# A transformer block with routed experts: slots from running counts in place of one-hot tables, contiguous tile loads, gathered results, loops written out

## The chip, the cores and the metric

One core of a Trainium2 chip runs the whole kernel. The metric is device microseconds of one execution. Three runs of the kernel before took 1058.29 us in the median, from 1054.02 to 1061.53.

## The reference, cut to what matters

The input `x` holds 32 sequences of 256 positions with 128 features. A small product of a condition vector gives each sequence shifts, scales and gates.

1. `h = layernorm(x) * (1 + ca) + sa`.
2. The attention walks over positions 64 to 255 one by one. Position i attends over the last 64 outputs and itself, so each output depends on the ones before: a scan. `v` then goes through `tanh(v) * h + h`, a layer norm, a gate and a residual, which gives a new `x`.
3. `h2 = layernorm(x) * (1 + cb) + sb`. A router takes the two best of eight experts for each of the 8192 tokens: `logits = h2 @ router_w + router_b`, `top_k(logits, 2)`, a softmax over the two.
4. `y = relu(h2 @ W1[e] + b1[e]) @ W2[e] + b2[e]` for the two experts `e` of a token, weighted and summed, then gated and added to `x`.

Everything is float32. The kernel computes an expert only for tokens that chose it, in tiles of 128 token rows.

## The kernel before, in words

**Blocks and scan steps.** The 256 positions are 16 blocks of 16 positions. A block has 32 x 16 = 512 tokens, in four groups of 128 rows. Blocks 0 to 3 are the first window; a scan step s (0 to 11) computes the attention values of block s + 4 from the 64 positions before. All engines follow one schedule written in ticks: 21 ticks a step (`TICKS`). At tick 1 TensorE weighs the old window (`cross_scores`, `weigh_old`, lines 927 to 944). At ticks 2 to 17 VectorE solves 16 small dependent steps (`step_mix`, line 1436), each of which needs an exponential of ScalarE (`step_exp`, L761). At tick 18 the values go out (`values_cols`, `values_rows`), the scores of the next step are made (`scores`, L923) and VectorE finds their maximum (`window_max`, from L1388). ScalarE copies the new values to `v_rows` (L752), SyncE stores them into the ring of rows in SBUF (`store_values`, L420) and passes the word on when they have landed (`rows_stored`, L453). The next `weigh_old` (L942) waits for that word.

**Epilogue.** In step s the epilogue of block s + 3 runs beside the scan: transposing back (`y_to_rows`, L865), two layer norms, whose reciprocal roots GpSimd makes (`rstd_of`, L614 to L619), the modulated `h2_row` (L1219), the logits (L907) and the choice of two experts (`route_a`, `route_b`, from L1239). Blocks 0 to 2 have this alone, before the first scan step, and block 15 has it alone after the last. `normalise` (L717) stands at ticks 10 to 13 of ScalarE's order and waits for the second `rstd_of`.

**Routing by chunk.** The 16 blocks form four chunks (6, 4, 3 and 3 blocks). After the last block of a chunk `route(n)` (PE line 968, DVE line 1274) ranks the tokens of each expert with a triangular matrix, gives each token a slot, and turns the slots into a list of token rows by tile with one-hot products on TensorE (L979, from L1326, L1328 and L1333). All engines stand at this point. The result is `take_row` and `give_row`, a row number for each place of a tile, and `experts`, the expert of each tile.

**Tiles.** There are 162 tiles in all. A tile is gathered from `h2_dram` by an indirect DMA of GpSimd (`gather`, L632), transposed (`tile_transpose`, L987), multiplied by the expert's W1 (`tile_hidden`, L994; SyncE loads the 256 KB of W1 for each tile, L470), passed through ReLU (L773), multiplied by W2 (`tile_output`, L1002 and L1003), and scattered to `y_dram` in token order by a second indirect DMA (`scatter`, L640). It is taken at one tick and goes through the five stages in the next ticks, each engine having it at a fixed place in its order. Steps 3 to 9 take 14 tiles each, from tick 0 on, steps 10 and 11 take 16 each, and 32 follow in a tail after block 15. The steps 0 to 2 have none.

**Results.** SyncE loads both results of a block contiguously (`load_results`, L441), VectorE combines them (`combine`, L1374 to L1381), SyncE stores them (L448). Blocks 0 to 9 are combined in steps 7 to 11, blocks 10 to 15 in and after the tail.

**Loops.** TensorE, ScalarE and VectorE run the steps of a segment (0 to 2, 3 to 6, 7 to 9, 10 and 11) in a hardware loop; GpSimd's and SyncE's orders are written out.

## Time and profile before

| what | value |
|---|---|
| median of three runs | 1058.29 us |
| the profiled execution's own time | 1057.15 us |
| its span | 1055.2 us |
| granted clock of TensorE, mean | 0.768 |
| TensorE busy | 696.9 us, 66% |
| VectorE busy | 687.7 us, 65% |
| ScalarE busy | 431.6 us, 41% |
| GpSimd busy | 431.6 us, 41% |
| DMA traffic | 95.85 MB, mean 91 GB/s |

The span runs from the first to the last instruction; 2 us lie outside. No engine is busy all the time, so the shares alone don't tell what bounds the kernel. The stretches differ: 0 to 101.6 us load and normalise the input, 101.6 to 168.4 are the epilogues of blocks 0 to 2, 168.4 to 903.1 the twelve scan steps with three routings between them, 903.1 to 943.4 the last epilogue and routing, and the rest is the tail and the last results. The clock is near full only where tiles are worked on.

### The profile page before, as it was taken

Reading aid. Unit: us, or ns where it says so; the run is one execution under the profiler, and the core shown is the slowest. Engines: PE = TensorE matmul, PEld = TensorE weight load, DVE = VectorE, ACT = ScalarE, POOL = GpSimd, SP = SyncE. Lnnn points to the kernel's source line nnn. Section 1 sums busy time; section 2 is a strip of 40 time slices with the busy share of each in tenths; the row PEclk is TensorE's granted clock in tenths of the full one; section 3 lists DMA queues with packets and bytes.
Section 4 is the critical chain, followed back from the end, with each engine's and each line's share of the span. In section 5 each row is a group of like instructions: output and inputs, shape, how many; then the busy total and the mean of one; then the engine's idle time right before and its main releaser. Section 6 shows DMA issues by size and latency. Waiting matters only on the chain. (4 is left out here: it accounts for less than half of the span.)

```text
span 1055.2 us, 27835 instructions
## 1 busy us (share of the span) xinstructions
PE 696.9 (66%) x8150; PEld 651.4 (62%) x8151; DVE 687.7 (65%) x3289; ACT 431.6 (41%) x1482; POOL 431.6 (41%) x572
## 2 busy tenths in 40 slices
PE   2236114335358988888896797979669898249970
PEld 2125113325257878888786697979659788249960
DVE  5592447888887586757677587877866868450034
ACT  0341222232310756556470282828307556206740
POOL 7490110010001746546450473736236564117770
PEclk8558556575665999889896697969859989659995
DMA  9930000000001424344330553536134463116663
GB/s 174 149 100 1 10 10 12 11 10 20 4 16 38 145 87 130 100 107 124 89 94 13 138 162 100 156 106 165 47 93 132 130 164 109 25 41 173 181 164 103
DMA packets 92277, 95.85 MB, mean 91 GB/s; under 512 B 11665, under 2 KB 65361, under 8 KB 92178
## 3 DMA queue, kind: packets, MB, share of 16 engines
q1 hardware_dynamic: 79474, 72.49, 27.2%
q0 software_dynamic: 10624, 21.26, 7.7%
q10 hardware_dynamic: 2080, 1.05, 0.4%
q8 instruction: 30, 0.49, 0.2%
q14 instruction: 69, 0.57, 0.2%
HBM read 72.59 MB, written 19.01 MB: 87 GB/s over the span
## 5 line engine op out<-in xcount | busy, mean ns | idle before, releaser
L632 POOL DMA_INDIRECT xg<-h_dram,take_row x162 | 158.3, 977 | 209.0 <-DVE give_row L1361 148.6
L640 POOL DMA_INDIRECT y_dram<-y_out,give_row x162 | 165.4, 1021 | 120.8 <-ACT y_out L780 82.5
L773 ACT ACTIVATE hid<-ps_h,b_sb 128x128 f32<-128x128 f32 x648 | 185.6, 375 | 0.9 <-issue 0.3
L994 PE MATMUL ps_h<-x_T,w_cur 128*128 128x128 f32 x1296 | 176.2, 280 | 8.6 <-ACT hid L773 8.6
L1002 PE MATMUL ps_y<-w_sb,hid 128*128 x1296 | 174.0, 277 | 8.1 <-ACT y_out L780 6.6
L994 PEld LDWEIGHTS ps_h<-x_T,w_cur 128*128 128x128 f32 x1296 | 160.8, 194 | 18.8 <-issue 17.5
L1002 PEld LDWEIGHTS ps_y<-w_sb,hid 128*128 128x128 f32 x1296 | 158.5, 193 | 10.5 <-issue 10.5
L767 ACT ACTIVATE x_T<-ps_x 128x128 f32<-128x128 f32 x162 | 44.6, 276 | 173.4 <-PE ps_x L987 160.8
L614 POOL TENSOR_TENSOR rstd<-mv,eps_t 128x4 f32<-128x4 f32 x32 | 6.6, 207 | 239.4 <-DVE mv L1184 181.9
L1442 DVE SCALAR_TENSOR_TENSOR prod<-wgt,cross 128x1 f32<-128x1 f32 (+3 forms) x192 | 33.5, 174 | 104.7 <-ACT wgt L761 101.1
L761 ACT ACTIVATE wgt<-cross 128x1 f32<-128x1 f32 (+3 forms) x192 | 61.9, 322 | 83.3 <-DVE cross L1456 44.9
L942 PE MATMUL ps_wide<-ring_rows,prob_T 32*32 32x128 f32 x1536 | 70.5, 359 | 23.8 <-SPq L453 19.0
L901 PE MATMUL ps_epi<-ident,h_row 128*128 128x128 f32 x64 | 13.2, 343 | 103.8 <-DVE h_row L1219 103.8
L942 PEld LDWEIGHTS ps_wide<-ring_rows,prob_T 32*32 32x32 f32 x1536 | 64.1, 146 | 27.9 <-issue 26.1
L1374 DVE TENSOR_SCALAR yc<-yc,g_all 128x128 f32<-128x128 f32 x64 | 18.0, 306 | 91.3 <-DMA yc<-y_dram 91.0
L780 ACT ACTIVATE y_out<-ps_y 128x128 f32<-128x128 f32 x162 | 45.2, 279 | 75.1 <-PE ps_y L1003 74.1
L901 PEld LDWEIGHTS ps_epi<-ident,h_row 128*128 128x128 f32 x64 | 9.2, 174 | 107.6 <-DVE h_row L1219 107.6
L979 PE MATMUL ps_epi<-v_rows,o_rows 128*128 128x56 f32 (+2 forms) x256 | 55.8, 414 | 28.3 <-DVE v_rows L1333 28.3
L1444 DVE TENSOR_TENSOR prod<-cross,wgt 128x16 f32<-128x16 f32 (+3 forms) x192 | 73.4, 382 | 0.1
L979 PEld LDWEIGHTS ps_epi<-v_rows,o_rows 128*128 128x128 f32 x256 | 55.2, 331 | 29.2 <-DVE v_rows L1333 29.2
L1003 PE MATMUL ps_y<-b_sb,ones 128*128 x324 | 62.9, 276 | 0.0
L1451 DVE TENSOR_REDUCE col<-prod 128x16 f32<-128x16 f32 (+3 forms) x192 | 56.2, 293 | 0.0
(226 smaller groups left out, 1419.1 us busy)
## 6 DMA issues: line engine op xcount, KB each, us to landing
w_cur<-in_L_ffn_W_dram SPq DMA_DIRECT2D x162, 256.0 KB
yc<-y_dram SPq DMA_DIRECT2D x32, 256.0 KB
x_sb<-in_L_attn_feature_dram SPq DMA_DIRECT2D x32, 128.0 KB, 10.0
h_dram<-h_row SPq DMA_DIRECT2D x16, 256.0 KB
out_dram<-yc SPq DMA_DIRECT2D x64, 64.0 KB
ring_rows<-v_rows SPq DMA_DIRECT2D x48, 64.0 KB
xg<-h_dram,take_row POOLq DMA_INDIRECT x162, 3.3
y_dram<-y_out,give_row POOLq DMA_INDIRECT x162, 2.6
```

The lines of the kernel that those rows point to most:

```text
L632: pool.indirect_dma_start(xg[:, q, :], None, h2_dram[0:TOK * (blk0 + nb), :], bass.IndirectOffsetOnAxis(take_row[:, tile0 + n:tile0 + n + ...
L640: pool.indirect_dma_start(y_dram, bass.IndirectOffsetOnAxis(give_row[:, tile0 + n:tile0 + n + 1], 0), y_out[:, q, :], None).then_inc(s_giv ...
L761: act.activation(wgt[:, j, 0:j + 1], cross[:, 0:j + 1, j], ACT.Exp, scale=-1.0, bias=neg_max[:, j:j + 1]).then_inc(s_e, 1)
L773: m = act.activation(hid[:, i % 2, f, :], ps_h[:, i % 2, 128 * f:128 * (f + 1)], ACT.Relu, bias=b1_sb[:, e, f:f + 1])
L780: act.activation(y_out[:, i % RING, :], ps_y[:, 0:128], ACT.Copy).then_inc(s_yo, 1)
L942: m = pe.matmul(ps_wide[quad, D * b8:D * (b8 + 1)], prob_T[quad, b8, k, :], ring_rows[quad, k, b8, :], start=(k == 0), stop=(k == 1))
L979: pe.matmul(ps_epi[:, 0:nt], oh_lo[q % 2][:, c, r, :], oh_hi[q % 2][:, c, r, 0:nt], start=(m == 2 * t0), stop=(m == 2 * (t0 + nr) - 1)).th ...
L994: m = pe.matmul(ps_h[:, i % 2, 128 * f:128 * (f + 1)], w1_cur[:, i % WRING, 128 * f:128 * (f + 1)], x_T[:, i % 2, :], start=True, stop=True)
L1002: pe.matmul(ps_y[:, 0:128], hid[:, i % 2, f, :], w2_sb[:, e, f, :], start=(f == 0), stop=False)
L1003: pe.matmul(ps_y[:, 0:128], ones[:, :], b2_sb[:, e, :], start=False, stop=True).then_inc(s_y, 1)
L1444: dve.tensor_tensor(prod[:, 0:TB, 0:j + 1], cross[:, 0:j + 1, 0:TB].rearrange("p l i -> p i l"), wgt[:, j, 0:j + 1].unsqueeze(1).to_broadc ...
L1451: dve.tensor_reduce(col[:, 0:TB], prod[:, 0:TB, 0:j + 1], AX.X, ALU.add).then_inc(s_sum, 1)
```

## The change

- **Slots at once.** After each block, VectorE adds its tokens to a running count by expert (`picks`), TensorE ranks them (`rank`), and VectorE writes each token's slot in an expert's region of `xs_dram` (`slots_of`). The four `route` calls and their one-hot products are gone.
- **Rows scattered.** GpSimd scatters the eight 128-row groups of a block (two choices, four groups) to their slots straight from `h2_rows`, now double-buffered. After the last block of a chunk it also writes zero rows behind each of the eight experts' regions. The store of `h2_row` by SyncE is gone.
- **Tiles contiguous.** SyncE loads each tile from one row number (`x_row`) and stores each result tile to `y_dram` at a fixed place. GpSimd no longer takes part in a tile.
- **Results gathered.** GpSimd gathers a block's results with eight indirect DMAs by `y_slots`, in place of SyncE's two contiguous loads.
- **Tables.** 19 small VectorE operations per chunk, placed among the epilogue of the next block.
- **Six chunks** (4, 4, 3, 2, 2 and 1 blocks), 170 tiles: 5 at the end of step 1, then 9, 9, 8, 8 + 4, 12, 12, 11 + 4, 13, 14 + 4 and 10 in steps 2 to 11, 9 + 2 beside block 15, and 36 in the tail. "+ 4" are tiles of the next chunk, at ticks 17 to 20.
- **Loops written out** on TensorE, ScalarE and VectorE.

```diff
-CHUNKS = ((0, 6, 56), (6, 4, 42), (10, 3, 32), (13, 3, 32))
+CHUNKS = ((0, 4), (4, 4), (8, 3), (11, 2), (13, 2), (15, 1))
+TILE_TICKS = {
+    0: ((1, 16, 5), (2, 0, 9), (3, 0, 9), (4, 0, 8), (5, 0, 8)),
+    1: ((5, 17, 4), (6, 0, 12), (7, 0, 12), (8, 0, 11)),
+    2: ((8, 17, 4), (9, 0, 13), (10, 0, 14)),
+    3: ((10, 17, 4), (11, 0, 10), (12, 0, 9)),
+    4: ((12, 19, 2), (13, 0, 21)),
+    5: ((13, 21, 15),),
+}
+COMBINE = {6: (0, 1), 7: (2, 3), 9: (4, 5), 10: (6, 7), 11: (8, 9), 12: (10,), 13: (11, 12, 13, 14)}
+REST = (15,)
...
+            def load_tile(i):
+                n, q = TILE_CHUNK[i], i % RING
+                if i == TILE0[n]:
+                    sp.wait_ge(s_tabs, n + 1)
...
+                if i >= RING:
+                    sp.wait_ge(s_xTp, i - RING + 1)
+                row = sp.value_load(x_row[0:1, i:i + 1], min_val=0, max_val=NROWS - 128)
+                sp.dma_start(xg[:, q, :], xs_dram[bass.ds(row, 128), :]).then_inc(s_xg[q], 16)
...
+            def store_tile(i):
+                q = i % RING
+                sp.wait_ge(s_yo, i + 1 + SEED2)
+                sp.dma_start(y_dram[128 * i:128 * (i + 1), :], y_out[:, q, :]).then_inc(s_give[q], 16)
...
+            def scatter(blk):
+                b = blk % 2
+                pool.wait_ge(s_h2r, blk + 1)
+                pool.wait_ge(s_slot, blk + 1)
+                for k in range(2):
+                    for g in range(G):
+                        at = slots[:, k, G * blk + g:G * blk + g + 1]
+                        pool.indirect_dma_start(xs_dram, bass.IndirectOffsetOnAxis(at, 0), h2_rows[:, b, g, :], None
+                                                ).then_inc(s_sc[b], 16)
+            def fill(n_th):
+                for e in range(E):
+                    pool.indirect_dma_start(xs_dram, bass.IndirectOffsetOnAxis(fill_at[:, e:e + 1], 0), zeros[:, :],
+                                            None).then_inc(s_fill, 16)
...
+            for blk in range(NSLOT - 1):
+                rstd_of(2 * blk + 1)
+                if blk:
+                    dispatch(blk - 1)
+                rstd_of(2 * blk + 2)
+            for s in range(FINAL + 1):
+                blk = s + NSLOT - 1
+                rstd_of(2 * blk + 1)
+                dispatch(blk - 1)
+                if len(COMBINE.get(s, ())) > 1:
+                    gather(COMBINE[s][1])
+                rstd_of(2 * blk + 2)
+                if s < FINAL and COMBINE.get(s + 1):
+                    gather(COMBINE[s + 1][0])
+            dispatch(NBLK - 1)
+            for blk in COMBINE[FINAL + 1] + REST:
+                gather(blk)
...
             def y_to_rows(blk):
                 pe.wait_ge(s_yT, blk + 1 + SEED)
+                if blk:
+                    pe.wait_ge(s_slot, blk)
...
-            def route(n):
-                blk0, nb, nt = CHUNKS[n]
...
+            def rank(blk):
+                pe.wait_ge(s_pick, blk + 1)
+                at = ps_epi[:, 0:E * (G + 1)].rearrange("p (e g) -> p e g", e=E)
+                pe.matmul(at, ones[:, :], cum[:, :, :], start=True, stop=False)
+                pe.matmul(at[:, :, 0:G], lower[:, :], ext[:, :, 1:G + 1], start=False, stop=True
+                          ).then_inc(s_rank, 1)
...
             for blk in range(NSLOT - 1):
                 body(None, blk, False)
             for s in range(FINAL):
                 body(s, s + NSLOT - 1, True)
             body(FINAL, NBLK - 1, False)
             body(FINAL + 1, None, False)
```

`dispatch(blk)` is `scatter(blk)`, with `fill` behind it where the block ends a chunk. `gather(blk)` waits until the chunk's result tiles have landed and the buffer is free, and issues eight indirect DMAs.

## Rows read from the trace of the kernel before

**Rows 1.** Stretches: us, then busy (x) of PE, PEld, DVE, ACT, POOL; PEclk, DMA share, GB/s.
```profile
124.90:146.30 21.40, 4.10 (x16) 3.21 (x16) 10.04 (x51) 4.58 (x11) 3.10 (x8) 0.50 0.04 12
212.80:257.90 45.10, 19.33 (x367) 17.41 (x367) 38.00 (x197) 12.52 (x35) 3.11 (x8) 0.63 0.06 12
304.10:336.60 32.50, 21.91 (x100) 21.44 (x100) 26.01 (x71) 1.23 (x4) 0.00 (x0) 0.59 0.06 9
449.00:505.40 56.40, 48.69 (x643) 46.30 (x641) 38.80 (x198) 32.49 (x119) 31.19 (x36) 0.90 0.39 108
560.80:584.70 23.90, 14.59 (x68) 14.25 (x68) 18.15 (x60) 1.27 (x4) 0.00 (x0) 0.60 0.07 12
585.20:647.80 62.60, 54.06 (x641) 49.87 (x641) 44.72 (x229) 33.22 (x118) 36.85 (x42) 0.80 0.50 139
759.50:779.50 20.00, 11.63 (x55) 11.22 (x53) 14.34 (x53) 1.25 (x4) 0.00 (x0) 0.59 0.08 13
842.50:903.10 60.60, 51.74 (x685) 48.98 (x686) 44.51 (x229) 36.29 (x132) 30.96 (x36) 0.94 0.47 124
943.40:1031.30 87.90, 71.94 (x608) 70.71 (x608) 10.56 (x49) 49.31 (x192) 65.63 (x64) 0.93 0.61 169
```

**Rows 2.** Timeline around the start of step 5: start, us, instruction, idle before and releaser.
```profile
450.08 2.73 SPq L420 DMA_DIRECT2D ring_rows<-v_rows  x4
...
454.12 0.28 ACT L767 ACTIVATE x_T<-ps_x 128x128 f32<-128x128 f32 x1 [4.06 <-issue]
454.73 5.96 PEld L942 LDWEIGHTS ps_wide<-ring_rows,prob_T 32*32 32x32 f32 x128 [3.43 <-issue]
...
461.75 0.16 DVE L1442 SCALAR_TENSOR_TENSOR prod<-wgt,cross 128x2 f32<-128x2 f32 x1 [5.92 <-ACT wgt L761]
```

**Rows 3.** Chain that ended last, two tiles of the tail: start, us, what.
```profile
971.48 0.89 PE ps_h L994 x8
...
973.60 0.89 PE ps_h L994 x8
```

**Rows 4.** POOL's timeline at the end of the tail.
```profile
1027.59 0.97 POOL L640 DMA_INDIRECT y_dram<-y_out,give_row  x1 [0.30 <-issue]
```

**Rows 5.** POOL's timeline in the epilogue of block 1, both reciprocal roots.
```profile
129.75 0.20 POOL L619 TENSOR_TENSOR nmr<-nmean,rstd 128x4 f32<-128x4 f32 x1
133.81 0.20 POOL L614 TENSOR_TENSOR rstd<-mv,eps_t 128x4 f32<-128x4 f32 x1 [3.86 <-DVE mv L1210]
...
135.32 0.20 POOL L619 TENSOR_TENSOR nmr<-nmean,rstd 128x4 f32<-128x4 f32 x1
```

**Rows 6.** POOL's and ACT's timeline in step 1, which has no tiles.
```profile
217.64 0.20 POOL L619 TENSOR_TENSOR nmr<-nmean,rstd 128x4 f32<-128x4 f32 x1
...
233.36 0.49 ACT L717 ACTIVATE z_sb<-x_sb,nmr,rstd 128x128 f32 x1 [0.60 <-POOL nmr L619]
```

**Rows 7.** POOL's and ACT's timeline in step 4, which has 14 tiles.
```profile
398.63 0.20 POOL L619 TENSOR_TENSOR nmr<-nmean,rstd 128x4 f32<-128x4 f32 x1
...
421.68 0.48 ACT L717 ACTIVATE z_sb<-x_sb,nmr,rstd 128x128 f32 x1
```

**Rows 8.** Groups by line, exponentials: busy us, mean ns, idle before and releasers.
```profile
L761 ACT ACTIVATE wgt<-cross 128x1 f32<-128x1 f32 (+3 forms) x192 | 61.9, 322 | 83.3 <-DVE cross L1456 44.9 <-DVE cross L1434 37.2
```

**Rows 9.** DVE's timeline at the start of step 8.
```profile
647.82 0.71 DVE L1407 STREAM_TRANSPOSE prob_T<-score 128x512 f32<-128x512 f32 x1 [1.75 <-issue]
```

**Rows 10.** PE's timeline in step 7, the first pass of its loop.
```profile
591.15 2.74 PE L942 MATMUL ps_wide<-ring_rows,prob_T 32*32 32x128 f32 x42
595.67 4.63 PE L942 MATMUL ps_wide<-ring_rows,prob_T 32*32 32x128 f32 x86 [1.78 <-issue]
```

**Rows 11.** DVE's and SP's timeline where the tail begins.
```profile
943.25 0.19 DVE L1361 TENSOR_TENSOR give_row<-z_sb 128x32 uint32<-128x32 f32 x1
...
944.47 2.23 SPq L470 DMA_DIRECT2D w_cur<-in_L_ffn_W_dram  x4
```

**Rows 12.** DVE's timeline, the last block's combine.
```profile
1046.76 0.87 DVE L1374 TENSOR_SCALAR yc<-yc,g_all 128x128 f32<-128x128 f32 x4 [3.20 <-DMA yc<-y_dram]
```

726 lines of the change are left out of this document (333 added, 393 removed).

## The prediction

> **What bounds the kernel now.** I read the stretches first, because no engine is busy for more than two thirds of the span. [rows 1] show four kinds of time. An epilogue block alone takes 21.4 us with every engine mostly idle: a chain of short waits. A scan step without tiles takes 45.1 us, with VectorE busy for 38. A scan step with 14 tiles takes 56.4 us, with TensorE busy for 48.7. And after each chunk comes a routing of 32.5, 23.9 and 20.0 us in which GpSimd does nothing at all. The step after the second routing takes 62.6 us instead of 56.4.
>
> The timeline of a step's start comes next [rows 2]. SyncE issues the four stores of `v_rows` from 450.08 on, which takes 2.73 us, and only at 454.73, when they have landed, does TensorE begin the 6 us of `weigh_old`. The second tile's transposition stands behind it, ScalarE's next exponential behind that tile, and so VectorE idles for 5.92 us until 461.75. Whatever is late by less than that at a step's start costs nothing.
>
> In the tail a tile costs TensorE 2.12 us [rows 3]. GpSimd's two indirect DMAs per tile take 1.27 us each: 0.97 busy and 0.30 between two [rows 4]. That is 2.5 us for a tile, so GpSimd bounds the end of the tail, and its last scatter is issued at 1027.59.
>
> **The change part by part**, against the profiled execution's own 1057.15 us (span 1055.2), which is 1.1 us below the median of 1058.29.
>
> *Routings inside the scan* go: 32.5 + 23.9 + 20.0 = 76.4 us less [rows 1]. The slow restart goes with them, 62.6 − 56.4 = 6 us less (I count the clear one only).
>
> *Tiles in the scan.* Before, a step with 14 tiles costs 56.4 − 45.1 = 11.3 us over an empty one and one with 16 tiles 60.6 − 45.1 = 15.5 [rows 1]: 7 × 11.3 + 2 × 15.5 = 110 us. After, ten steps have tiles from tick 0. The stall of 5.92 us at the first tick is there with any number of tiles [rows 2], so 8 or 9 tiles save only the later ticks. I take 9.3 us for the four steps with 8 or 9 and 10.5 for the six with 10 to 14: 100 us. 10 us less.
>
> *GpSimd's bunches.* A block's scatter is 8 indirect DMAs, 8 × 1.27 = 10.2 us; the zero rows of a chunk and the gather of a block are 8 more each. They stand between the two reciprocal roots of an epilogue, and ScalarE's `normalise` waits for the second, with the exponentials of the scan queued behind it. The room is in the trace. In block 1 the first root ends at 129.95 and the second at 135.52 [rows 5]. With 10.2 us between them and 1.7 us for the second root, it ends at 142.9 or so: 7.5 us late, in blocks 1 and 2, on a serial path. Block 0 has no scatter before it. In step 1 the room is from 217.84 to 233.36 [rows 6]: 15.5 us. Sixteen DMAs (20.4) and the root (1.7) take 22.1, and the chain starts 2.5 us later (next part): 9 us late. In a step with tiles the room is 421.68 − 398.83 = 22.9 us [rows 7], so 8 DMAs cost nothing and 16 are about 3 us late with that shift. Where the second eight are a gather, VectorE's combine at the middle of the step waits for the landing as well. Step by step I take 3 (step 5), 2 (6), 5.5 (7), 3 (8), 2 (9), 16 (10, which has 24 DMAs) and 8 (11, where the gather of block 8 waits for tiles of that same step): 39.5 us, with step 1 48.5.
>
> *Slots.* Each block adds `picks` (2 operations), a rank on TensorE and `slots_of` (4 or 5 operations), some 2 to 2.5 us in all, and `y_to_rows` waits for them. In blocks 1 and 2 nothing hides this: 2 us each. In the steps it lies in the 5.92 us stall of [rows 2]; steps 0 and 1, whose stall is shorter, pay 3 us in all. The 19 table operations lie beside the scan's small steps and cost 2 us over all chunks beyond the bunches that cover them. Blocks: 2 × (7.5 + 2) = 19 us more. Steps: 5 more.
>
> *Tiles at ticks 17 to 20* (end of steps 1, 5, 8 and 10). Their products stand before the next step's `y_to_rows` and `cross_scores` on TensorE. SyncE's load for them waits for a product at tick 21, and its stores of `v_rows`, 2.73 us of issue and 2 us of landing, are queued behind that wait. With some 2 us for each of the two products that then stand before `weigh_old`, and the stores' 4.7 us behind them, it starts about 6.5 us later than in [rows 2], four times: 26 us. If TensorE ran ahead it would be 0; if the stall of [rows 2] were added whole it would be 12 each.
>
> *Loops written out.* ScalarE idles 4.06 us at the loop's end [rows 2], but what its first exponentials of a step wait for is VectorE's `cross` of L1434, 37.2 us in all [rows 8], so I gain nothing there. VectorE loses 1.75 us at the start of step 8 [rows 9] and about as much in two other steps: 5 us less. Against this, the first pass of step 7's loop shows TensorE standing 1.78 us in the middle of `weigh_old` with no wait of the program, and 9.2 us for `weigh_old` from end to end instead of 6.2 [rows 2, 10]. Written out, every step is a first pass. It may cost nothing or 3 us in each of ten steps. Step 7 also had the restart and the loads of two blocks' results, so I take a value near the lower end, 3 us in all.
> The Trainium skill (Runtime: NRT & Kernel Launch, Instruction fetch mechanics) says that sequential fetch is mostly hidden and that a taken branch is what stalls, which is why kernels prefer unrolling. By that rule the loop ends would be paid today and this term would be a gain. The gap in the middle of `weigh_old` [rows 10] speaks against half of it.
>
> *The last epilogue.* Before, 903.1 to 943.4 for epilogue and routing [rows 1]: 40.3 us. After, a routing of about 20 us goes, the bunch of 16 DMAs moves the second root by 20.4 + 1.7 − 5.6 = 16.5 us (5.6 as in [rows 5]), and slots take 2.5: 39.3 us. 1 less. Nine tiles run beside it and are hidden.
>
> *The tail.* Before, from 943.4 to the end of the span: 111.8 us. After, 38 tiles: 37 × 2.12 = 78.4, 2 us at the low clock at its start. After the last tile's transposition come four more ticks (8.7), SyncE's stores of that tile and of block 13 with their landing (5, an estimate from the 4.7 us of four stores in [rows 2]), 8 gathers (10.2), their landing (3, estimated alike), and combine and last store as now, from 1046.76 to 1055.2 (8.4) [rows 12]: 35.3. SyncE is new on this path. It issues a weight load each 0.63 us (2.23 us for four, the last one being some 0.33 long), and loading a register costs up to 0.75 us, since 1.03 us pass from the table to its first issue [rows 11]. A tile needs a register, two loads and a store: 0.5 to 0.75 + 2 × 0.63 + 0.4 to 0.68 us, 2.2 to 2.7 us against TensorE's 2.12. I take 5 us for the lag beyond the lead of five tiles, with bounds 0 and 22. 78.4 + 2 + 5 + 35.3 = 121. 9 more.
>
> Sum: −76.4 − 6 − 10 + 48.5 + 19 + 5 + 26 − 5 + 3 − 1 + 9 = +12.1. GpSimd's 25 or so added constants lie in the 101.6 us in which the input is loaded, where it waits for that; I take nothing, and 5 us as the bound. 1057.15 + 12.1 = 1069.3, rounded to **1070 us.** The routings are gained, and GpSimd's bunches, the transitions and a longer tail take it back.
>
> **The rivals.**
> - *A, faster: the waits overlap instead of adding.* Place: the starts and middles of the steps with 16 DMAs or tiles at ticks 17 to 20. VectorE already idles 5.92 us there [rows 2]. If delays beyond the first fall into the same idle time, most of 39.5 and 26 us goes: 42 less, 1028 us. It decides where `normalise` comes no later than 28 us after a step's start in steps 5 to 9. For it: a sum of waits is always an upper bound. Against: [rows 7] leave 22.9 us of room where 22.1 and a late start are needed.
> - *B, faster: every loop end is paid.* 4.06 us of [rows 2] at ten step ends on the path: 40 less, 1030 us. Against: in that row's step it hides behind VectorE. This is the skill's rule above.
> - *C, slower: fetching written-out code.* If each of ten steps stands as step 7 did, `weigh_old` takes 591.15 to 600.3 = 9.2 us instead of 6.2 [rows 2, 10]: 30 us instead of 3, 1097 us.
> - *D, slower: SyncE becomes the bound.* At 2.7 us a tile the 38 of the tail lag by 37 × 0.6 = 22 us instead of 5, and steps with 12 to 14 tiles a little: 1090 us.
>
> **How the numbers follow.** Less than 1% can't be told from no change here; that is 1047.7 to 1068.9. Forecast 0.33 (own range 1056 to 1084: slower 0.19, same 0.14). A 0.29 (faster 0.28, same 0.01). B 0.07 (0.06, 0.01). C 0.17 (slower 0.16, same 0.01). D 0.14 (slower 0.10, same 0.04). Together: faster 0.34, same 0.21, slower 0.45. The range takes in A's and C's middle: 1026 to 1100.
>
> **What would show it.** Right: no stretch without GpSimd work after 190 us; blocks 1 and 2 about 31 us each; step 10 the longest, with `normalise` waiting for GpSimd for over 10 us; `weigh_old` starting late after steps 1, 5, 8 and 10; a tail of 38 tiles at 2.1 to 2.3 us. Wrong: steps of 54 us in spite of 16 DMAs (A); gaps with no wait inside runs of matmuls in each step (C); TensorE waiting for `xg` in each tile of the tail (D). If the epilogues of blocks 1 and 2 stay at 21 us, the price of the scatter is wrong.

## The result: 2.2% slower

The changed kernel takes 1081.53 us (median, 1079.59 to 1084.95) against 1058.32 us before on the same chip: ratio 1.0223, 95% interval 1.0191 to 1.0255. On a second chip the same pair gave 1.0181 (1.0147 to 1.0215), so that the loss is clear of noise and about 2%. The forecast was 1070: the direction was right, the time lies in the range, and the loss is twice what was said (23.2 us between the medians against 11.7). The profiled execution took 1083.22 us, its span 1081.2, with a mean granted clock of 0.768 like before.

Stages of the changed kernel, in the view of stretches, with the columns of [rows 1]: block 1, steps 1, 5, 6 and 10, the last epilogue, and the 38 tiles of the tail.

```profile
133.20:162.90 29.70, 5.14 (x20) 4.14 (x20) 11.11 (x58) 4.49 (x13) 11.27 (x17) 0.50 0.06 18
231.10:284.60 53.50, 21.93 (x384) 19.30 (x385) 41.82 (x224) 13.23 (x36) 18.94 (x24) 0.62 0.19 54
462.50:517.00 54.50, 39.24 (x527) 35.87 (x527) 42.31 (x224) 24.14 (x82) 26.66 (x32) 0.75 0.35 101
517.00:585.40 68.40, 56.37 (x677) 52.16 (x677) 45.15 (x237) 35.10 (x128) 26.78 (x32) 0.88 0.43 119
769.20:838.50 69.30, 51.39 (x641) 48.18 (x641) 46.70 (x255) 32.27 (x116) 27.12 (x32) 0.83 0.44 119
912.90:958.80 45.90, 29.30 (x191) 27.32 (x192) 15.85 (x87) 17.89 (x64) 19.86 (x24) 0.74 0.41 118
958.80:1046.40 87.60, 81.64 (x667) 79.22 (x667) 12.61 (x62) 53.57 (x210) 40.11 (x40) 0.94 0.67 189
```

The reader is to see that step 5, with a bunch of 16 indirect DMAs, takes no longer than a step before, that step 6, with the same number of GpSimd instructions, takes 14 us more, and that no engine is full in it. The twelve steps take, in order, 44.1, 53.5, 66.2, 56.7, 55.0, 54.5, 68.5, 57.8, 55.3, 70.7, 69.3 and 74.4 us.

The two profiles differ by 26.0 us, and the stages say where. The steps begin 187.0 us into the span instead of 168.4: 18.6 more (19 forecast with blocks 1 and 2). From there to the end of the scan 725.9 instead of 734.7: 8.8 less (14.9 forecast). Last epilogue 45.9 instead of 40.3: 5.6 more (1 less forecast). Tail 122.4 instead of 111.8: 10.6 more (9 forecast). The load of the input varies from run to run: the first `y_to_rows` lies at 102.3 and 105.9 us in the two profiles of the kernel before (the second is experiment 6) and anywhere from 103.7 to 110.4 in those of the changed kernel and its variants. So what follows goes by stage lengths beside the ratios.

Three readings of the trace led to the experiments. First GpSimd in block 1, its timeline; [rows 5] is the same place before:

```profile
132.24 0.20 POOL L603 TENSOR_TENSOR nmr<-nmean,rstd 128x4 f32<-128x4 f32 x1
133.04 1.18 POOL L614 DMA_INDIRECT xs_dram<-h_rows,slots  x1 [0.60 <-issue]
...
142.23 0.96 POOL L614 DMA_INDIRECT xs_dram<-h_rows,slots  x1 [0.30 <-issue]
143.21 0.21 POOL L598 TENSOR_TENSOR rstd<-mv,eps_t 128x4 f32<-128x4 f32 x1
...
144.76 0.20 POOL L603 TENSOR_TENSOR nmr<-nmean,rstd 128x4 f32<-128x4 f32 x1
```

The second root ends 12.5 us behind the first instead of 5.6.

Second the start of step 6, behind four tiles at ticks 17 to 20 of step 5; SyncE's and TensorE's timelines, in which [rows 2] answers for the step without such tiles:

```profile
505.09 0.33 SPq L442 DMA_DIRECT2D xg<-xs_dram  x1
518.56 0.33 SPq L453 DMA_DIRECT2D w_cur<-in_L_ffn_W_dram  x1
...
521.96 0.33 SPq L453 DMA_DIRECT2D w_cur<-in_L_ffn_W_dram  x1
522.34 3.91 SPq L415 DMA_DIRECT2D ring_rows<-v_rows  x4
```

```profile
520.51 1.13 PE L976 MATMUL ps_h<-x_T,w_cur 128*128 128x128 f32 x8 [0.67 <-ACT hid L760]
521.48 1.15 PE L994 MATMUL ps_y<-w_sb,hid 128*128 x8
...
522.89 1.66 PE L921 MATMUL ps_scan<-prob_T,s_T 32*32 32x16 f32 x107
526.13 0.51 PE L921 MATMUL ps_scan<-prob_T,s_T 32*32 32x16 f32 x21 [1.58 <-issue]
528.17 5.78 PE L930 MATMUL ps_wide<-ring_rows,prob_T 32*32 32x128 f32 x128 [1.54 <-SPq L426]
```

SyncE's queue stands from 505.4 to 518.6 at the weights of a tile whose buffer is freed by a product that TensorE has not run yet; only behind it come the stores of `v_rows`, 3.91 us of issue. TensorE has the late tiles' products before `cross_scores`. `weigh_old` begins 11.3 us after the step's start instead of about 5; the other transitions show 13.1, 12.7 and 12.2. And VectorE goes on only much later, because the second exponential of the step (`wgt`) comes late. Its timeline, and ScalarE's:

```profile
538.59 0.16 DVE L1433 SCALAR_TENSOR_TENSOR prod<-wgt,cross 128x2 f32<-128x2 f32 x1 [1.44 <-ACT wgt L747]
```

```profile
536.20 0.28 ACT L768 ACTIVATE y_out<-ps_y 128x128 f32<-128x128 f32 x1 [7.39 <-PE ps_y L995]
536.37 0.80 ACT L697 ACTIVATE z_sb<-ps_epi,nmr,rstd 128x128 f32<-128x128 f32 x2
537.06 0.28 ACT L753 ACTIVATE x_T<-ps_x 128x128 f32<-128x128 f32 x1
537.21 1.16 ACT L760 ACTIVATE hid<-ps_h,b_sb 128x128 f32<-128x128 f32 x4
538.21 0.34 ACT L747 ACTIVATE wgt<-cross 128x2 f32<-128x2 f32 x1
```

`weigh_old` is over at 533.96, and the exponential starts 4.25 us later. Of these, 2.25 are TensorE's products of late tiles, which `y_out` waits for, and 2.0 are what stands before the exponential in ScalarE's list. All four steps behind late tiles show the same 4.25, in both profiles of the changed kernel; in the other steps with tiles it is 0.47, and in all such steps of the kernel before.

Third, step 10, whose tenth tick is 14.4 us long (VectorE's timeline), and the four parts of the last `normalise` (ScalarE's):

```profile
807.39 0.29 DVE L1365 TENSOR_SCALAR yc<-yc,g_all 128x128 f32<-128x128 f32 x1 [11.45 <-DMA yc<-y_dram,y_slots]
```

```profile
940.43 0.49 ACT L703 ACTIVATE z_sb<-x_sb,nmr,rstd 128x128 f32<-128x128 f32 x1 [4.79 <-POOL nmr L603]
...
941.98 0.51 ACT L703 ACTIVATE z_sb<-x_sb,nmr,rstd 128x128 f32<-128x128 f32 x1
...
945.16 0.48 ACT L703 ACTIVATE z_sb<-x_sb,nmr,rstd 128x128 f32<-128x128 f32 x1
948.13 0.28 ACT L768 ACTIVATE y_out<-ps_y 128x128 f32<-128x128 f32 x1 [2.49 <-PE ps_y L995]
948.31 0.48 ACT L703 ACTIVATE z_sb<-x_sb,nmr,rstd 128x128 f32<-128x128 f32 x1
```

### The profile page after: what moved, and what is told of

Same layout as the page of the kernel before. It is cut to its first block, busy times and chain, and to the rows that moved or that the text cites. A ratio compares the mean times of both kernels' runs of the same rounds, so it can differ in the third digit from the quotient of the medians.

```text
span 1081.2 us, 26710 instructions
## 1 busy us (share of the span) xinstructions
PE 702.2 (65%) x8094; PEld 646.8 (60%) x8094; DVE 643.1 (59%) x3274; ACT 442.0 (41%) x1529; POOL 411.4 (38%) x575
## 4 chain that ended last, share of the span: by engine, by line
PE 39%; DVE 19%; POOL 14%; issue 9%; ACT 8%; SPq 5%; DMA 4%; ACTq 1%; POOLq 0%; DVEq 0%
PE ps_h L976 10%; PE ps_y L994 10%; PE ps_wide L930 5%; POOL xs_dram L614 4%; PE ps_wide L944 4%; POOL yc L635 3%; ACT hid L760 3%; DVE prod L1435 3%; DMA ring_rows<-v_rows 2%; PE ps_y L995 2%; SPq L399 2%; POOL xs_dram L620 2%; PE ps_scan L911 2%; DVE col L1442 2%; POOL x_sb L586 2%
## 5 line engine op out<-in xcount | busy, mean ns | idle before, releaser
L976 PE MATMUL ps_h<-x_T,w_cur 128*128 128x128 f32 x1360 | 192.2, 287 | 20.5 <-ACT hid L760 14.0
L994 PE MATMUL ps_y<-w_sb,hid 128*128 x1360 | 190.5, 285 | 20.2 <-ACT y_out L768 19.7
L760 ACT ACTIVATE hid<-ps_h,b_sb 128x128 f32<-128x128 f32 x680 | 195.1, 379 | 10.4 <-issue 7.6
L976 PEld LDWEIGHTS ps_h<-x_T,w_cur 128*128 128x128 f32 x1360 | 173.9, 199 | 34.7 <-issue 31.1
L635 POOL DMA_INDIRECT yc<-y_dram,y_slots x128 | 126.4, 987 | 168.0 <-issue 93.4
L994 PEld LDWEIGHTS ps_y<-w_sb,hid 128*128 128x128 f32 x1360 | 171.4, 198 | 26.9 <-issue 26.4
L614 POOL DMA_INDIRECT xs_dram<-h_rows,slots x128 | 126.5, 988 | 62.5 <-issue 42.3
L889 PE MATMUL ps_epi<-ident,h_rows 128*128 128x128 f32 x64 | 15.3, 385 | 122.5 <-DVE h_rows L1199 122.5
L889 PEld LDWEIGHTS ps_epi<-ident,h_rows 128*128 128x128 f32 x64 | 10.2, 193 | 126.7 <-DVE h_rows L1199 126.7
L930 PE MATMUL ps_wide<-ring_rows,prob_T 32*32 32x128 f32 x1536 | 68.5, 357 | 26.1 <-SPq L426 26.0
L969 PE MATMUL ps_x<-ident,xg 128*128 128x128 f32 x170 | 48.9, 288 | 16.7 <-ACT x_T L753 16.7
L995 PEld LDWEIGHTS ps_y<-b_sb,ones 128*128 128x128 f32 x340 | 53.3, 198 | 0.0
## 6 DMA issues: line engine op xcount, KB each, us to landing
x_sb<-in_L_attn_feature_dram SPq DMA_DIRECT2D x32, 128.0 KB, 10.6
```

The source lines that it names most:

```text
L614: pool.indirect_dma_start(xs_dram, bass.IndirectOffsetOnAxis(at, 0), h2_rows[:, b, g, :], None).then_inc(s_sc[b], 16)
L635: pool.indirect_dma_start(yc[:, b, k, g, :], None, y_dram[0:128 * TILE0[n_th + 1], :], bass.IndirectOffsetOnAxis(at, 0)).then_inc(s_yc[b], 16)
L760: m = act.activation(hid[:, i % 2, f, :], ps_h[:, i % 2, 128 * f:128 * (f + 1)], ACT.Relu, bias=b1_sb[:, e, f:f + 1])
L930: m = pe.matmul(ps_wide[quad, D * b8:D * (b8 + 1)], prob_T[quad, b8, k, :], ring_rows[quad, k, b8, :], start=(k == 0), stop=(k == 1))
L969: pe.transpose(ps_x[:, 0:128], xg[:, i % RING, :], ident[:, :]).then_inc(s_xTp, 1)
L976: m = pe.matmul(ps_h[:, i % 2, 128 * f:128 * (f + 1)], w1_cur[:, i % WRING, 128 * f:128 * (f + 1)], x_T[:, i % 2, :], start=True, stop=True)
```

## The experiments

Each is the changed kernel with one edit, but for the fifth (no edit), the sixth (the kernel before) and the two that combine. The changed kernel itself ran on two chips only. Below it is put at 1.020 of the kernel before, the mean of its two ratios, which lie 0.4% or 4 us apart; for experiments 7 and 8, which ran on the chip of its second ratio, that ratio, 1.0181, is used. A transition is the start of a step behind tiles at ticks 16 to 20.

**1. The second root ahead of the scatter** in blocks 1, 2 and 15.

```diff
             for blk in range(NSLOT - 1):
                 rstd_of(2 * blk + 1)
+                rstd_of(2 * blk + 2)
                 if blk:
                     dispatch(blk - 1)
-                rstd_of(2 * blk + 2)
...
-                dispatch(blk - 1)
+                if s < FINAL:
+                    dispatch(blk - 1)
...
                 rstd_of(2 * blk + 2)
+                if s == FINAL:
+                    dispatch(blk - 1)
```

> The changed kernel with one edit on GpSimd: in the epilogues that run without a scan (blocks 1, 2 and 15) the second reciprocal root stands before the scatter and the zero rows instead of behind them. Theory 1 (GpSimd's bunch holds ScalarE's normalise back, and the costs add): blocks 1 and 2 each 7 to 8 us shorter, the epilogue of block 15 17 to 24 us shorter, together 32 to 38 us, about 1046 us. Rival (the bunch only moves: what needs the scattered rows or the slots is late instead): block 15's gain is lost again because the first tiles of the tail wait for their rows, and only the 15 us of blocks 1 and 2 stay, about 1067 us.

Measured: ratio 1.0018 (0.9989 to 1.0047), 1.8% less than the changed kernel. Blocks 1 and 2 take 22.7 and 22.8 us instead of 29.7 and 29.4: the bunch cost 7 us in each, and what is left of the change there is 1.4. In the last epilogue the first tile comes 38.8 us after block 15's `y_to_rows` instead of 45.9, but the end only 2.6 to 4.1 us earlier (164.1 against 168.2 and, in the second profile of the changed kernel, 166.7). The theory had 17 to 24 us there. Two things are in its way. The second root ends some 13 us earlier, but ScalarE's `normalise` starts 22.1 to 28.2 us after `y_to_rows` instead of 27.5 to 35.4, behind the tiles in its list (experiment 10). And part of the rest is lost in the tail, where the second tile waits 2.13 us for its load, as the rival said; more on the tail in experiments 7 and 9.

**2. No more than 8 indirect DMAs ahead of the second root** in a step (`late` is the same as `pair` in this run).

```diff
-                dispatch(blk - 1)
-                if len(COMBINE.get(s, ())) > 1:
+                pair = s < FINAL and len(COMBINE.get(s, ())) > 1
+                late = pair or (s == FINAL and False)
+                if not late:
+                    scatter(blk - 1)
+                if pair:
                     gather(COMBINE[s][1])
...
                 rstd_of(2 * blk + 2)
+                if late:
+                    scatter(blk - 1)
+                if blk - 1 in LAST and (s < FINAL or late):
+                    fill(LAST[blk - 1])
```

> The changed kernel with GpSimd's order edited in scan steps 0 to 11 alone: at most eight indirect DMAs stand between the two reciprocal roots (the scatter, or the gather where the step combines two blocks), the rest comes behind the second root. Theory 1 (costs add): steps 1, 5, 7, 8, 10 and 11 get shorter by the forecast's terms, 9 + 3 + 5 + 3 + 16 + 8, about 44 us, 1038 us. Rival A (waits overlap; a bunch of 16 beside tiles was hidden already): only step 1 (9 us) and steps 10 and 11 (24 DMAs and the late gather, together some 14 us of VectorE's wait at the middle of step 10) gain, 15 to 25 us, about 1060 us.

Measured: ratio 1.0055 (1.0026 to 1.0085), 1.5% or 15 us less. By steps, against the changed kernel's first profile: step 1 2.5 less, step 6 3.6, step 9 2.6, step 10 5.5, step 11 5.3; step 3 2.2 less and step 2 2.0 more; steps 5, 7 and 8 the same. Against the second profile (experiment 5) step 1 gains 1.1 and step 9 nothing, so only steps 6, 10 and 11 are clear. Bunches beside tiles are mostly hidden, as rival A said. In step 10 the tenth tick shrinks from 14.4 us to 4.0, yet the step by 5.5 only. TensorE's timeline of this kernel has the rest:

```profile
819.54 0.47 PE L978 MATMUL ps_x<-ident,xg 128*128 128x128 f32 x1 [6.95 <-DMA xg<-xs_dram]
```

Scatter and zero rows now come behind the root, so the tiles of chunk 3 at ticks 17 to 20 are loaded later, and TensorE waits for the first of them: a stall that was removed gave way to a new one. The same shows in step 1: its tenth tick shrinks from 8.5 us to 2.0, and TensorE then waits 4.03 and 1.32 us for the loads of its first two tiles.

The price of a bunch in those two steps is seen better where there are no late tiles, from experiment 4 to experiment 8: step 1 goes from 53.4 to 46.9 us and step 10 from 68.7 to 58.2, that is 6.5 and 10.5 us, of 9 and 16 forecast.

**3. The stores of `v_rows` at tick 18**, ahead of the loads of ticks 18 to 20, and the word on their landing at tick 20.

```diff
+                    if s < FINAL and t == 18:
+                        store_values(s)
+                    if s < FINAL and t == 20:
+                        rows_stored(s + 1)
...
-                if s < FINAL:
-                    store_values(s)
-                    rows_stored(s + 1)
```

> The changed kernel with one edit on SyncE: the four stores of the new values into the ring of rows are issued at tick 18 and their landing is passed on at tick 20, instead of both behind the loads of ticks 18 to 20. Theory 1 (in the four steps with tiles at ticks 17 to 20 the next weigh_old waits for SyncE's queue): 4 times 4 to 6 us less, about 1060 us, with weigh_old starting 6 to 7 us after window_sum instead of 11. Rival (the late tiles' products on TensorE before y_to_rows and cross_scores are what delays the step, so the stores were not last): under 4 us in all, within 0.4% of 1081 us.

Measured: ratio 1.0118 (1.007 to 1.0165), some 9 us less. At the start of step 6, SyncE's and TensorE's timelines:

```profile
514.01 2.46 SPq L415 DMA_DIRECT2D ring_rows<-v_rows  x4
```

```profile
518.03 1.13 PE L977 MATMUL ps_h<-x_T,w_cur 128*128 128x128 f32 x8 [0.94 <-ACT hid L761]
...
520.40 1.67 PE L922 MATMUL ps_scan<-prob_T,s_T 32*32 32x16 f32 x107
...
523.73 4.98 PE L931 MATMUL ps_wide<-ring_rows,prob_T 32*32 32x128 f32 x126
```

The step starts at 514.2 here, so `weigh_old` comes 9.4 us behind it, 2 less than before the edit (3.7, 2.9 and 5.2 less in steps 2, 9 and 11), and now right behind `cross_scores` with no wait for the rows. What ends last is TensorE's own queue: the late tiles' products. By the ratio SyncE accounts for 2 to 3 us of a transition, TensorE's order for most of the rest. The profiled execution is the fastest of its four (1067.4 us, median 1075.3), so its stages say less.

**4. No tiles at ticks 16 to 20**, the same number of tiles in all.

```diff
-    0: ((1, 16, 5), (2, 0, 9), (3, 0, 9), (4, 0, 8), (5, 0, 8)),
-    1: ((5, 17, 4), (6, 0, 12), (7, 0, 12), (8, 0, 11)),
-    2: ((8, 17, 4), (9, 0, 13), (10, 0, 14)),
-    3: ((10, 17, 4), (11, 0, 10), (12, 0, 9)),
+    0: ((2, 0, 11), (3, 0, 10), (4, 0, 9), (5, 0, 9)),
+    1: ((6, 0, 14), (7, 0, 13), (8, 0, 12)),
+    2: ((9, 0, 16), (10, 0, 15)),
+    3: ((11, 0, 13), (12, 0, 10)),
```

> The changed kernel with the same 170 tiles and chunks, but none at ticks 16 to 20 of steps 1, 5, 8 and 10: those tiles are spread over the next steps from tick 0 on (11, 10, 9, 9; 14, 13, 12; 16, 15; 13 and 10 tiles). Theory 1 (a transition costs about 12 us, a tile added at a tick behind the first only 0.5 to 1): 4 times 12 less, 17 tiles more at 0.8 us, about 35 us less, 1046 us. Rival (the late tiles use time in which TensorE stands anyway, and only the work is moved): within 8 us of 1081 us.

Measured: 1047.71 us, ratio 0.9834 (0.9794 to 0.9873), 3.7% or 39 us less and faster than the kernel before. Steps 5, 6 and 10 in the view of stretches:

```profile
457.10:511.80 54.70, 41.92 (x545) 38.60 (x545) 42.41 (x223) 25.38 (x87) 26.94 (x32) 0.78 0.36 100
511.80:569.60 57.80, 49.36 (x640) 46.34 (x640) 45.01 (x237) 32.81 (x117) 26.93 (x32) 0.91 0.49 134
741.50:810.10 68.60, 50.57 (x672) 47.41 (x670) 46.69 (x255) 35.03 (x128) 26.72 (x32) 0.93 0.44 123
```

Step 5 with nine early tiles takes 54.7 as with eight early and four late ones, and step 6 takes 57.8 instead of 68.4. Steps 2 and 9 are 10.4 and 12.3 us shorter (9 by 9.5 against the second profile), step 11 4.1. The edit also spreads the tiles otherwise over the steps, which costs step 4 2.5 us and the others under 1. `weigh_old` begins 4.7 to 5.8 us after the start again in steps 2, 6 and 9, so 6 to 8 us of each of these transitions were its delay. The other 3.8 lie behind it: from its end to the second exponential pass 0.47 us in the three steps, as in step 5, instead of 4.25. ScalarE's timeline in step 6, where `weigh_old` ends at 522.17:

```profile
522.47 0.28 ACT L753 ACTIVATE x_T<-ps_x 128x128 f32<-128x128 f32 x1 [4.63 <-PE ps_x L969]
522.64 0.29 ACT L747 ACTIVATE wgt<-cross 128x2 f32<-128x2 f32 x1
```

**5. The changed kernel again.**

> The changed kernel itself, unaltered, beside the kernel before on this chip: the anchor for the three others of this call, and a second profile of the same program, which says how far one stage's length moves between two profiles. Expected: ratio to before 1.022 as in the result; steps 2, 6, 9 and 11 again 66 to 74 us (within 1 us each of the first profile), the first y_to_rows anywhere from 102 to 110 us, because the runs so far differ there.

Measured: 1083.44 us, ratio 1.0181 (1.0147 to 1.0215). Stage by stage the second profile agrees within 2 us, but for step 9 with 67.9 instead of 70.7; the last epilogue agrees to 0.1. The first `y_to_rows` comes at 108.8 instead of 103.7, but the span differs by 1.3 only. A stage that moves by under 3 us between two kernels tells nothing by itself.

**6. The kernel before, its loops written out.**

```diff
-            with pe.Fori(0, NSLOT - 1) as blk:
+            for blk in range(0, NSLOT - 1):
...
-                with pe.Fori(s0, s1) as s:
+                for s in range(s0, s1):
```

and the same on ScalarE and VectorE.

> The kernel before with its loops over blocks and steps written out on TensorE, ScalarE and VectorE, and nothing else changed. It isolates one part of the change. Theory (my sum): loop ends on VectorE give 5 us, the first pass through code costs 3: the same within 2 us, ratio 0.998, range 0.994 to 1.002. Rival B (every loop end is paid, some 4 us at each of ten step ends): ratio 0.96 to 0.97. Rival C (fetching written-out code makes weigh_old 9.2 us instead of 6.2 in each step): ratio 1.02 to 1.03, with TensorE standing without a wait of the program in most steps. From the trace of the changed kernel, in which TensorE stands without a wait in three places (6.7 us) against two (4.5 us), I expect the first theory.

Measured: ratio 0.9985 (0.9965 to 1.0004): the same, and both rivals on code are out. The page of the profile counts the packets of instruction fetch by queue (packets, MB, share). On q8 they are 30 (0.49 MB) in the kernel before, and here, as in the changed kernel, 69:

```profile
q8 instruction: 69, 1.13, 0.5%
```

The other fetch queue, q14, has 69 packets before and 61 here, so all fetches together go from 1.06 to 1.63 MB. TensorE stands without a wait of the program beside a fetch on q8 in two places of the kernel before (4.5 us together), in three here (2.76, 3.50 and 2.92 us) and in three of the changed kernel (2.07, 1.58 and 3.05; the row at 526.13 above is the second). Against this the loop ends on VectorE [rows 9] are gone. The Trainium skill (Runtime: NRT & Kernel Launch, Instruction fetch mechanics) says that the step from one block of sequential code to the next is mostly hidden, and that a taken branch stalls when its target lies outside the code that is held. These runs agree with the first half but for those places. The second half brought nothing measurable here, the stall of [rows 2] at a loop's end lying beside VectorE's work.

**7. Block 11's result stored at tick 32 of the tail** instead of 26. In the changed kernel the four stores stand between two tile loads (SyncE's, TensorE's and GpSimd's timelines):

```profile
1025.53 0.34 SPq L442 DMA_DIRECT2D xg<-xs_dram  x1
...
1027.55 2.64 SPq L421 DMA_DIRECT2D out_dram<-yc  x4
1031.58 0.34 SPq L442 DMA_DIRECT2D xg<-xs_dram  x1
...
1033.79 0.34 SPq L442 DMA_DIRECT2D xg<-xs_dram  x1
```

```profile
1035.14 2.04 PE L976 MATMUL ps_h<-x_T,w_cur 128*128 128x128 f32 x8 [3.19 <-issue]
```

```profile
1032.59 0.94 POOL L635 DMA_INDIRECT yc<-y_dram,y_slots  x1 [29.98 <-DMA out_dram<-yc]
...
1049.48 0.94 POOL L635 DMA_INDIRECT yc<-y_dram,y_slots  x1 [7.19 <-DMA out_dram<-yc]
```

```diff
-                    elif t == 26:
+                    elif t == 32:
```

> The changed kernel with one line altered: in the tail SyncE stores block 11's result at tick 32, behind the last tile load, instead of at tick 26 in front of the last four. In the trace of the changed kernel these four stores take SyncE 2.64 us at 1027.55, and TensorE then idles 3.19 us at 1035.14 and runs its next products at 2.04 us. Theory: the stores starve TensorE, and the longest gap between two tile starts of the tail (7.5 us) becomes 2.2 to 3: 4 to 5 us less than the changed kernel. Rival: SyncE is behind anyway, by one load per tile (2.2 us each), and the gap only moves to the next tiles or to the end: 0 to 1 us. A second rival: the gather of block 13, which waits for block 11's store, becomes later than the tiles: up to 3 us slower.

Measured: 1088.65 us, ratio 1.0236 (1.021 to 1.0262), 5 us slower than the changed kernel on the same chip. TensorE's gap went and the last tile came 129.6 us after `y_to_rows` instead of 133.5 (130.9 in the second profile of the changed kernel), but GpSimd's gathers came late (its timeline in this run):

```profile
1045.88 0.94 POOL L635 DMA_INDIRECT yc<-y_dram,y_slots  x1 [43.05 <-DMA y_dram<-y_out]
...
1065.53 0.94 POOL L635 DMA_INDIRECT yc<-y_dram,y_slots  x1 [0.30 <-DMA out_dram<-yc]
```

The gather of block 13 begins at 1045.88 and those of 14 and 15 follow without a pause: 24 indirect DMAs in a row, 31.5 us, up to 10 us before the end. My theory on the stall was right and its gain never reached the end; the second rival decided, with 5 us for its 3.

**8. Edits 1, 2, 4 and 7 together.**

> The changed kernel with four edits of the experiments in one: the second root ahead of the scatter in blocks 1, 2 and 15; at most 8 indirect DMAs ahead of the second root in a step; no tiles at ticks 16 to 20; block 11's store at tick 32. Alone they gave, against 1087 us on that chip (1063.4 times 1.0223): 21, 18 and 39 us, the last one is expected to give 5. Theory (the costs lie in different places and add, but for the parts of the second edit that lie in steps 6 and 9, which the third empties of their late start): 14 + 4 + 12 + 39 + 5 = 74 us less than the changed kernel, ratio to before 0.952. Rival (they overlap, as the sum of the prediction overstated the bunches): no more than 55 less, ratio 0.97. Rival (they add in full): 83 less, ratio 0.944. Steps 2, 6 and 9 should be 56 to 58 us, 10 and 11 62 to 66, blocks 1 and 2 22.7.

Measured: 1020.88 us, ratio 0.961 (0.9588 to 0.9632), 62.6 us less than the changed kernel on the same chip. If edit 7 costs its 5 us here too, which was not tested apart, it would be 68 without it. The three others, 19 + 15 + 39 alone, add to 73, so all but some 5 us add. Steps 2 to 10 take 54.3 to 58.3 us, step 11 still 68.1.

**9. The tail's stores of blocks 11 and 12 issued by GpSimd**, between its gathers, and no longer by SyncE at ticks 26 and 34. Not shown: the new semaphore and the waits for it.

```diff
-                    elif t == 26:
-                        store_result(comb[0])
-                    elif t == 34:
-                        store_result(comb[1])
...
             for blk in COMBINE[FINAL + 1] + REST:
+                if blk - 2 in COMBINE[FINAL + 1][:2]:
+                    store_result_pool(blk - 2)
                 gather(blk)
```

> The changed kernel with the tail's stores of blocks 11 and 12 issued by GpSimd between its gathers instead of by SyncE at ticks 26 and 34. Storing block 11 later on SyncE took 3.9 us off the last tile (gap of TensorE gone) but held up the gather of block 13, so that GpSimd's last gather began 163 - 157 = 6 us later and the end with it. Theory (both are queue order): with the stores off SyncE the last tile starts some 130 us after block 15's y_to_rows instead of 133, the gathers of blocks 13 and 14 are over by 120, the last gather begins when the last tile is stored, and the end comes 3 to 5 us before the changed kernel's, ratio 1.014 to 1.016. Rival: SyncE lags by its loads alone and GpSimd's issue of 8 more DMAs delays the gathers: no gain, ratio 1.018 to 1.02.

Measured: ratio 1.0154 (1.0103 to 1.0204). From `y_to_rows` of block 15 to the end 164.4 us, against 168.2 and 166.7: 2 to 4 us less, with the last tile at 129.3. The ratio's interval does not tell it from the changed kernel; the stages hint at it, narrowly. The gather of block 14 still waits for its buffer (3.27 us), and that of block 13, free of it, now waits for the chunk's result tiles until 117.8, so the expected gathers by 120 did not come.

**10. Four tiles in step 12 instead of nine.**

```diff
-    3: ((10, 17, 4), (11, 0, 10), (12, 0, 9)),
+    3: ((10, 17, 4), (11, 0, 15), (12, 0, 4)),
```

> The changed kernel with only four tiles at the start of step 12 (the last epilogue) instead of nine; the other five run at ticks 10 to 14 of step 11. In the changed kernel the four parts of the last normalise begin 27.5, 29.0, 32.2 and 35.4 us after block 15's y_to_rows, against 9.5 to 10.7 before, because each part has its place in ScalarE's list behind a tile's work. Theory: with no tile there they follow each other within 2 us, the first tile of the tail starts at 39 to 40 us instead of 45.9, and step 11 grows by 0 to 2: 4 to 6 us less than the changed kernel, ratio 1.013 to 1.016. Rival: what ends the last epilogue is GpSimd's bunch of 16 and then routing and scatter, so the parts' spacing is hidden: first tile at 45 or later, and five tiles less beside the epilogue make step 11 slower: 0 to 2 us slower, ratio 1.02. A further result either way: SyncE has its loads for the tail earlier or not.

Measured: ratio 1.0122 (1.0079 to 1.0166), some 8 us less. ScalarE's timeline:

```profile
942.70 1.65 ACT L703 ACTIVATE z_sb<-x_sb,nmr,rstd 128x128 f32<-128x128 f32 x4 [9.79 <-POOL nmr L603]
```

The four parts of `normalise` are one run of 1.65 us again instead of 7.9 from the first to the last start, and the first tile of the tail comes after 39.2 us, where the forecast had said 39.3. Experiment 1, which moves the root and keeps the tiles, has 38.8: the two waits hide each other, and either edit alone takes away some 7 us. Step 11 with five more tiles did not grow (72.3 against 74.4 and 74.2).

**11. After a transition, tiles from tick 3 on.**

```diff
-    1: ((5, 17, 4), (6, 0, 12), (7, 0, 12), (8, 0, 11)),
+    1: ((5, 17, 4), (6, 3, 12), (7, 0, 12), (8, 0, 11)),
```

and the same in chunks 0, 2 and 3.

> The changed kernel with the tiles at ticks 16 to 20 of steps 1, 5, 8 and 10 kept, but the tiles of steps 2, 6, 9 and 11 at ticks 3 on instead of 0 on. It splits the 12 us that a transition costs. weigh_old begins 6 to 8 us later there than in other steps, as forecast; the rest is the first tick, 9.1 to 13.4 us long against 4.6 to 7.7. Theory: that rest is the stall of a tile at tick 0 that stands behind the late work of the tiles before, so it goes with the tile: first tick 1 to 3 us, steps 2, 6, 9 and 11 some 3 to 6 us shorter each, weigh_old as late as now; in all 12 to 20 us less than the changed kernel, ratio 1.00 to 1.007. Rival: the first tick waits for weigh_old and cross_scores alone, however late, and the three ticks at the start were free room for tiles: steps the same or up to 2 us longer, ratio 1.018 to 1.025.

Measured: ratio 1.0113 (1.0061 to 1.0165), some 9 us less, with an interval of 5 to either side. The profiled execution is the slowest of its four (1082.5 us, median 1077.8), so its stages show little of it. My theory fell in its mechanism: the first tick (from VectorE's first product of the step to its second) is not 1 to 3 us but 12.5, 10.5, 11.7 and 13.0 us, so no tile of its own step makes it long. From the end of `weigh_old` to the second exponential still pass 4.10 us. Steps 6 and 9 are 5 and 2 to 4 us shorter, in part because the seven ticks behind the first take 12.8 us instead of 16.0 in step 6; steps 2 and 11 change by under 2, and step 10 is 3.3 longer.

**12. All edits that gained together**: 1, 2, 4 and 9, and in step 12 seven tiles. Edits 3 and 11 bear on late tiles, of which edit 4 leaves none in the scan.

> All edits that gained, together: the second root ahead of the scatter in blocks 1, 2 and 15, at most 8 indirect DMAs ahead of it in a step, no tiles at ticks 16 to 20, the tail's stores of blocks 11 and 12 on GpSimd, and in step 12 only seven tiles (16 in step 11). The same without the last two, but with the misplaced store at tick 32, took 1020.9 us, ratio 0.961. Theory: the late gathers cost 6 us of that and the stores on SyncE 4, the shorter step 12 gives up to 3: ratio 0.950 to 0.954, 1010 us. Rival: step 11 with 16 tiles (68.1 us with 13) grows by more than the last epilogue gives back: ratio 0.957 to 0.962.

Measured: 1015.07 us, ratio 0.9558 (0.9503 to 0.9612), 4.4% faster than the kernel before. Step 11 takes 69.7 us even here. VectorE's and TensorE's timelines at its start, 780.1:

```profile
799.90 0.29 DVE L1383 TENSOR_SCALAR yc<-yc,g_all 128x128 f32<-128x128 f32 x1 [14.33 <-DMA yc<-y_dram,y_slots]
```

```profile
781.06 1.26 PE L939 MATMUL ps_scan<-prob_T,s_T 32*32 32x16 f32 x128
789.62 5.23 PE L948 MATMUL ps_wide<-ring_rows,prob_T 32*32 32x128 f32 x128 [7.30 <-SPq L427]
```

Two things meet: the loads of chunk 3's first tiles stand on SyncE before the stores of `v_rows`, and `combine` of block 8, written at the first tick, waits for a gather that needs all tiles of chunk 2, which end in step 10. That gather begins at 787.44, because the last result tile, ready at 780.9, stands in SyncE's queue behind the same loads and is stored only after 783.0. The second ends last, so this step's 11 us or so over the others are no transition of late tiles; that is why edit 4 gave only 4 us there.

## Why the prediction was half right

The sum was +12.1 us and the profiles differ by 26.0. The direction and most of the places were right. Too low were the transitions, the tiles in the scan and the last epilogue; too high were the bunches in the steps. Term by term:

- **Blocks 1 and 2**: 19 forecast, 18.6 measured up to the scan, in part by luck. The two blocks themselves are 16.2 longer. Experiment 1 splits this: 7.0 and 6.6 for the bunch (7.5 forecast), 1.4 each for slots (2). The other 2.4 are 1.2 for slots in block 0, which had been left out, and a start that is 1.4 later. For GpSimd's added constants at the start the sum had nothing, with 5 as the bound; in the second profile the start is 6.5 later, and what the constants do there was not isolated.
- **Routings and the restart** are gone as said; nothing of them came back in their own place.
- **Transitions, the main step that failed in the scan**: 6.5 us each, 26 in all, with 12 each as the bound. Steps 2, 6, 9 and 11 give back 10.4, 10.6, 12.3 and 4.1 without the late tiles, and the kernel 39 us. The delay of `weigh_old` was sized about rightly (6 to 8 us, in step 11 4.5) and both its causes are there, TensorE's products more than SyncE's stores (experiment 3). What the forecast left out is that the scan stands 3.8 us longer behind `weigh_old`, in each of the four places: products of late tiles on TensorE (2.25 us) and late tiles' work with two parts of the layer norm on ScalarE (2.0) come before the next exponential, where 0.47 us pass otherwise. Experiment 4 takes this away in steps 2, 6 and 9. "If the stall were added whole" was nearer than the middle. In step 11 most of the loss was something else.
- **Bunches in the steps**: 48.5 forecast, of which 8 stand for step 11's wait for a gather. That wait is some 11 us (68.1 us for the step in experiment 8, 56.7 for the others). Experiment 2 gave back 15 by the ratio and 19 by the stages, 5 of them in step 11. Steps 5, 7 and 8 with 16 DMAs pay nothing. Step 10 pays 5.5 and step 1 2.5 where late tiles take part of the gain, 10.5 and 6.5 where there are none (experiments 4 and 8), for 16 and 9 forecast. By its own numbers the forecast for 16 DMAs in a step with tiles was too high, too: 22.1 + 2.5 − 22.9 is 1.7 us, not 3. The room of [rows 7] had been read as used up, but VectorE waits in the same places for other things, and a wait in the shadow of another is free. Here rival A (0.29) was right, and the transitions did not follow it. Its sign came too: `normalise` begins 27.8, 28.7 and 28.3 us after the start in steps 5, 7 and 8, which take 54.5, 57.8 and 55.3 us.
- **Tiles in the scan**: 10 less forecast. With late tiles and bunches out of the way (experiment 8) steps 2 to 10 take 56.7 us on average, where my sum, slots included, has 55.2: 13 us over nine steps. Steps of 8 and 9 tiles, 54.5 to 57.1 us, are hardly shorter than one of 14 before [rows 1]. So the gain of this term was not there. I did not isolate why: slots and tables, or ticks that a few tiles lengthen as much as many. Over steps 2 to 11 the errors are +10 (transitions), +13 (tiles), +5 (step 11's wait) and −17 (bunches), and −4 in steps 0 and 1. These rounded figures add to 7; the scan came out 6 us over, by errors that partly cancel.
- **The last epilogue, the largest miss**: 39.3 forecast, 45.9 measured. The bunch came as computed (`normalise` 27.5 us after `y_to_rows`, against 9.5 + 16.5 = 26), and "nine tiles run beside it and are hidden" failed: ScalarE's list puts one part of `normalise` behind each tile's work, which is itself held up and from 942.1 us on runs at the low clock (0.50 granted). Experiment 10 takes five of the nine tiles away and lands on 39.2. Without the bunch before the root the tiles alone hold `normalise` up about as long (38.8 in experiment 1).
- **The tail**: 121 forecast, 122.4 measured, for partly the wrong reasons. Tiles came at 2.12 us up to 1017, then SyncE's loads at 2.21, and its 2.64 us of stores cost TensorE 3.19 at one stroke and slow products behind it. So rival D (0.14) holds for the last quarter of the tail alone. The end, 34.8 us behind the last tile against 35.3 forecast, hangs on GpSimd's gathers, which wait for SyncE's stores: moving the first to a later place on SyncE cost 5 us (7), taking both off SyncE gained some 3 (9), within the noise of the ratios.
- **Written-out code**: 3 forecast; experiment 6 gives −1.6 us (−3.7 to +0.4) for it and the loop ends together (−2 forecast); the two were not split. Rivals B and C (0.07, 0.17) are out.

The total missed by 14 us: 6.6 in the last epilogue, 6.1 in the scan, 1.6 in the tail, −0.4 in the blocks. The named signs came: no long stretch without GpSimd work in the scan, blocks at 29.7, `normalise` in step 10 waiting 10.0 us for GpSimd, `weigh_old` late at four places. Most tiles of the tail are 2.1 to 2.2 us apart, but 2.37 on average. One sign did not come: step 10 (69.3) was behind steps 9 and 11, where transition and gather count.

Open: what the 1.5 us per tile step consist of; why the start lies later in most profiles of the changed kernel; what the bunch and the tiles of the last epilogue cost when both are gone; and whether the two edits that experiment 12 has over experiment 8 add anything beyond taking back edit 7 (1015 with an interval of ±5, against 1021 − 5).

## What to carry to other kernels

Work that is put in the gaps of a serial chain is free only while its last piece is over before the chain's next link on the same engine: the same four tiles cost 10 to 12 us at the end of a step in three of four places, and at most 2.5 us a step when they are spread over the steps behind, from tick 0 on. Price a moved operation by what is listed behind it on each in-order queue, one by one, and put the short instruction that the chain waits for ahead of a bunch, not behind it. And when a stall is taken out of one queue, look which other queue hands it on: here SyncE's stores freed the buffers of GpSimd's last gathers.
